# Phase 1 of an attention and expert kernel: a doubled spectrum buffer, a split transform, one tap on ScalarE and a second bank for the turned rows

### What does this kernel compute?

```python
def attn(x):                                     # x: (8, 1024, 128)
    chunks = x.reshape(B, nc, C, D)              # C = 64 rows, 16 chunks
    Xh = jnp.fft.rfft(chunks, axis=2)            # 33 frequencies
    X_low, X_high = Xh[:, :, :4], Xh[:, :, 4:]
    A_low = complex(attention(X_low.real), attention(X_low.imag))   # 16 heads, block causal softmax
    H_r = gelu(causal_conv7(X_high.real, dw_r)) @ pw_r.T            # 7 taps along the frequencies
    H_i = gelu(causal_conv7(X_high.imag, dw_i)) @ pw_i.T
    g = sigmoid(chunks.mean(axis=2) @ gate_w.T)
    A_high = complex(H_r * g, H_i * g) + X_high
    return irfft(concat(alpha * A_low + (1 - alpha) * X_low, A_high), n=C)
x = layernorm(x + attn(x))
x = layernorm(x + moe(x))                        # 8 experts, the two with the largest distances to a centroid
```

### What was edited?

XF gets a second half and the parity of the step chooses it, so that the loop is written out by two; ScalarE's copy of spectrum t now waits only for the taps of t-2. TensorE does one half of the transform ahead of the turned probabilities and the other half behind them, and ScalarE's copies follow that order. Tap 0 of the imaginary convolution becomes a scaled copy on ScalarE. VectorE does taps 2 to 6 of it in one go after the residual, and none between the pieces of the softmax. The second half of the turned rows goes to bank 0 and no longer waits for the first to be emptied; both copies of turned rows come after both exponentials. A one-column Exp without input of this step is put ahead of them. The inverse's copies (Vs) alternate with the exponentials.

```diff
         xres = sb("xres", [P, TB, D])
         x1s = sb("x1s", [P, TB, D])
-        XF = sb("XF", [P, NC, C])
-        XR, XI = XF[:, :, 0:FR], XF[:, :, FR:C]
+        spare = sb("spare", [P, 1])
+        XF = sb("XF", [P, 2, NC, C])
         XL = sb("XL", [P, 2, 2, LT])
...
         def steps(eng, step, tail):
-            step(0, True, False, False)
-            step(1, True, True, False)
-            step(2, True, True, True)
-            with eng.Fori(3, B) as s_:
-                step(s_, True, True, True)
+            step(0, True, False, False, 0)
+            step(1, True, True, False, 1)
+            step(2, True, True, True, 0)
+            step(3, True, True, True, 1)
+            with eng.Fori(2, B // 2) as s_:
+                step(2 * s_, True, True, True, 0)
+                step(2 * s_ + 1, True, True, True, 1)
             tail()
...
         @block.tensor
         def _(pe):
-            def transform(t, T):
+            def transform(t, T, halves):
...
                 if T:
                     pe.wait_ge(s["vg_done"], 2 * (t - 1))
-                for h in range(2):
+                for h in halves:
                     for j in range(4):
...
             pe.wait_ge(s["const_in"], 32)
-            transform(0, False)
+            transform(0, False, range(2))
             pe.wait_ge(s["raw_in"], 32)
...
             pe.wait_ge(s["prep_cp"], 11)
-            def step(t, X, Y, T):
+            def step(t, X, Y, T, par):
                 def turned(h):
-                    pe.wait_ge(s["x1t_ev"], 2 * (t - 2) + h)
                     for j in range(4):
-                        mm = pe.transpose(ps[:, 7, j * P:(j + 1) * P], x1s[:, 4 * h + j, :], ident)
+                        mm = pe.transpose(ps[:, (7, 0)[h], j * P:(j + 1) * P], x1s[:, 4 * h + j, :], ident)
                     mm.then_inc(s["t_done"], 1)
-                if Y and not T:
-                    transform(t, T)
                 if Y:
+                    transform(t, T, range(0, 1))
...
                             mm = pe.transpose(ps[:, 2 + i, k * P:(k + 1) * P], Pb[:, i * NKV + k, :, :].rearrange("p h k -> p (h k)"), ident)
                         mm.then_inc(s["pt_done"], 1)
-                if T:
-                    transform(t, T)
                 if Y:
+                    transform(t, T, range(1, 2))
...
                         mm.then_inc(s["vt_done"], 1)
                 if T:
                     turned(1)
...
                     if Y and X and isinstance(t, int):
                         pe.wait_ge(s["ct_zero"], 1)
-                    pe.wait_ge(s["x1t_ev"], 2 * (t - 1))
                     for j in range(TB):
+                        if j % 4 == 0:
+                            pe.wait_ge(s["x1t_ev"], 2 * (t - 2) + j // 4 + 1)
                         mm = pe.matmul(ps[:, 7, j * C:(j + 1) * C], x1T[:, j, :], cT[:, :], start=True, stop=True)
...
             act.dma_start(cs[0:HD + NC, c1["mq"][0]:], g["cst1"][0:HD + NC, c1["mq"][0]:]).then_inc(s["mask_in"], 16)
-            def spectrum(t):
-                for h in range(2):
-                    act.wait_ge(s["dft_done"], 2 * t + h + 1)
-                    act.wait_ge(s["conv_done"], 2 * t)
-                    nc.scalar.activation(XF[:, 8 * h:8 * h + 8, :].rearrange("p c f -> p (c f)"), ps[:, h, :], ACT.Copy).then_inc(s["xr_ev"], 1)
+            def spectrum(t, T, par, h):
+                act.wait_ge(s["dft_done"], 2 * t + h + 1)
+                if T:
+                    act.wait_ge(s["conv_done"], 2 * (t - 1))
+                nc.scalar.activation(XF[:, par, 8 * h:8 * h + 8, :].rearrange("p c f -> p (c f)"), ps[:, h, :], ACT.Copy).then_inc(s["xr_ev"], 1)
             for h in range(2):
-                act.wait_ge(s["dft_done"], h + 1)
-                nc.scalar.activation(XF[:, 8 * h:8 * h + 8, :].rearrange("p c f -> p (c f)"), ps[:, h, :], ACT.Copy).then_inc(s["xr_ev"], 1)
+                spectrum(0, False, 0, h)
+            def first_tap(t, par, first):
+                act.wait_ge(s["xr_ev"], 2 * (t + 1))
+                if not first:
+                    act.wait_ge(s["gelu_done"], 2 * t)
+                nc.scalar.activation(YI[:, :, :], XF[:, par, :, FR + LOW - 1:C], ACT.Copy, scale=dw[:, 1, KS - 1:KS]).then_inc(s["tap_done"], 1)
             act.wait_ge(s["dw_in"], 48)
...
             nc.scalar.activation(cn[:, :, :].rearrange("p a e -> p (a e)"), ps[:, 0, 0:2 * E], ACT.Copy).then_inc(s["prep_cp"], 1)
-            def step(t, X, Y, T):
+            def step(t, X, Y, T, par):
                 def turned(h):
...
                     act.wait_ge(s["t_done"], 2 * (t - 2) + h + 1)
                     act.wait_ge(s["r_done"], t - 2)
-                    nc.scalar.activation(x1T[:, 4 * h:4 * h + 4, :].rearrange("p j m -> p (j m)"), ps[:, 7, :], ACT.Copy).then_inc(s["x1t_ev"], 1)
+                    nc.scalar.activation(x1T[:, 4 * h:4 * h + 4, :].rearrange("p j m -> p (j m)"), ps[:, (7, 0)[h], :], ACT.Copy).then_inc(s["x1t_ev"], 1)
...
                     nc.scalar.activation(G[:, i, :, 0:2 * n], y[:, :, :].rearrange("p (j c) f -> p j (c f)", c=2), ACT.Gelu).then_inc(s["gelu_done"], 1)
-                if Y and not T:
-                    spectrum(t)
+                if Y:
+                    spectrum(t, T, par, 0)
                 if Y:
...
                             act.wait_ge(s["ot_done"], 2 * (t - 1))
                         nc.scalar.activation(PT[:, i, :, :].rearrange("p k m -> p (k m)"), ps[:, 2 + i, :], ACT.Copy).then_inc(s["pt_ev"], 1)
-                if T:
-                    spectrum(t)
                 if Y:
+                    spectrum(t, T, par, 1)
                     gelu(t - 1, 1, not T)
...
                         nc.scalar.activation(VB[q0:q0 + HD, :, :, d, :], ps[q0:q0 + HD, 7, :].rearrange("p (i k e) -> p i k e", i=2, k=NKV),
                                              ACT.Copy).then_inc(s["v_ev"], 1)
+                    first_tap(t, par, not Y)
                 if T:
...
                     e = bass.ds(t, 1)
                     nc.scalar.activation(wts[:, e, 0:2 * HF].rearrange("p a h -> p (a h)"), st[:, 0:2 * HF], ACT.Copy).then_inc(s["whi_done"], 1)
+                if X:
+                    act.wait_ge(s["prep_al"], 2)
+                    if Y:
+                        act.wait_ge(s["unread"], t)
+                    nc.scalar.activation(spare[:, :], al[:, :], ACT.Exp).then_inc(s["unread"], 1)
                 def softmax(i):
...
                     nc.scalar.activation(Sb[:, i, :, :], Sb[:, i, :, :], ACT.Exp, scale=1.0 / 8).then_inc(s["exp_done"], 1)
-                if X:
-                    softmax(0)
-                if T:
-                    turned(0)
-                if Y:
-                    for h in range(2):
+                for h in range(2):
+                    if Y:
                         act.wait_ge(s["vt_done"], 2 * (t - 1) + h + 1)
...
                             act.wait_ge(s["z_done"], 2 * (t - 1))
                         nc.scalar.activation(Vs[:, 4 * h:4 * h + 4, :].rearrange("p j d -> p (j d)"), ps[:, 2 + h, :], ACT.Copy).then_inc(s["vs_ev"], 1)
+                    if X:
+                        softmax(h)
                 if T:
+                    turned(0)
                     turned(1)
-                if X:
-                    softmax(1)
                 if X:
...
                 dve.wait_ge(s["prep_cst"], 7)
-            def conv(t, i, first, taps):
-                y, x, n, off = ((YR, XR, HR, LOW), (YI, XI, HI, LOW - 1))[i]
+            def conv(t, par, i, first, taps):
+                y, n, off = ((YR, HR, LOW), (YI, HI, FR + LOW - 1))[i]
                 for k in taps:
                     m = n - k
-                    src = x[:, :, off:off + m]
+                    src = XF[:, par, :, off:off + m]
                     w = dw[:, i, KS - 1 - k:KS - k]
...
                         v.tensor_scalar(y[:, :, :], src, w, None, ALU.mult).then_inc(s["conv"], 1)
                     else:
-                        dve.wait_ge(s["conv"], 14 * t + 7 * i + k)
+                        if i and k == 1:
+                            dve.wait_ge(s["tap_done"], t + 1)
+                        else:
+                            dve.wait_ge(s["conv"], 13 * t + 6 * i + k)
                         ins = v.scalar_tensor_tensor(out=y[:, :, k:n], in0=src, scalar=w, in1=y[:, :, k:n], op0=ALU.mult, op1=ALU.add)
                         ins.then_inc(s["conv"], 1)
                 if KS - 1 in taps:
-                    dve.wait_ge(s["conv"], 14 * t + 7 * i + 7)
+                    dve.wait_ge(s["conv"], 13 * t + 6 * i + 7)
                     dve.sem_inc(s["conv_done"], 1)
...
                             ins = v.tensor_copy(XL[:, i, d, :].rearrange("p (c f) -> p c f", f=LOW)[:, :, i:LOW],
-                                                (XR, XI)[i][:, :, 0:LOW - i]).then_inc(s["xl_done"], 1)
+                                                XF[:, par, :, i * FR:i * FR + LOW - i]).then_inc(s["xl_done"], 1)
```

(14 more changed lines are left out.)

### What does the profiler show before the change?

One profiled execution on the slowest core, in us unless ns is written; L12 is line 12 of the kernel. 1 busy time (PEld: TensorE's weight loads), 2 busy tenths in 40 slices (PEclk: granted clock), 3 DMA queues, 4 the chain that ended last, 5 costly groups with the idle time before them and its releaser, 6 DMA issues.

```text
span 559.8 us, 13552 instructions
## 1 busy us (share of the span) xinstructions
PE 502.2 (90%) x3988; PEld 478.3 (85%) x3988; DVE 363.6 (65%) x1045; ACT 349.8 (62%) x746; POOL 289.5 (52%) x423
## 2 busy tenths in 40 slices
PE   4777989989989876999999999999999999999990
PEld 4665977977977665899999999999999999999980
DVE  3778798888888899733334465564646455666763
ACT  3465788788788567455555556566575756755551
POOL 0152545635635544454444446767676767654453
PEclk9879999999999965799999999999999999999996
DMA  8340164155253014110000001111111111100000
GB/s 225 123 125 15 51 170 128 55 154 132 64 142 108 2 46 53 25 27 17 22 16 22 16 22 26 36 35 36 35 36 36 36 35 35 35 21 16 21 30 28
DMA packets 47183, 31.56 MB, mean 56 GB/s; under 512 B 12123, under 2 KB 44710, under 8 KB 47126
## 3 DMA queue, kind: packets, MB, share of 16 engines
q1 hardware_dynamic: 42214, 21.77, 15.2%
q0 software_dynamic: 4096, 8.66, 5.7%
q10 hardware_dynamic: 816, 0.41, 0.3%
HBM read 22.13 MB, written 8.69 MB: 55 GB/s over the span
## 4 chain that ended last, share of the span: by engine, by line
PE 55%; DVE 4%; issue 1%; DMA 1%; ACT 1%; POOL 0%; DVEq 0%; ACTq 0%; POOLq 0%
PE ps L1657 26%; PE ps L1682 18%; PE ps L1672 9%; PE ps L1666 1%; DVE xT L1313 1%; DMA xs<-rows_dram,idx 1%; PE ps L1239 1%; POOL out_dram L1618 0%; DVE xs L1862 0%; ACT xs L1734 0%; DVEq L1587 0%; PE ps L1498 0%; ACT xT L1232 0%; DVE prod L1281 0%; DVE R L1287 0%
## 5 line engine op out<-in xcount | busy, mean ns | idle before, releaser
L1657 PE MATMUL ps<-wts,xh 128*128 x620 | 153.5, 330 | 0.1
L1847 DVE TENSOR_TENSOR h<-ps,sg 128x684 f32<-128x684 f32 x78 | 67.5, 866 | 82.9 <-PE ps L1657 75.1
L1635 POOL TENSOR_TENSOR xl<-xT,xh 127x128 fp32r<-127x128 f32 x155 | 68.0, 457 | 98.2 <-ACT xh L1751 92.2
L1682 PE MATMUL ps<-w2s,hT 115*128 (+1 forms) x930 | 116.5, 274 | 0.3 <-DVE xs L1862 0.3
L1682 PEld LDWEIGHTS ps<-w2s,hT 115*128 115x128 f32 (+1 forms) x930 | 109.9, 191 | 0.6 <-issue 0.6
L1657 PEld LDWEIGHTS ps<-wts,xh 128*128 128x128 f32 x620 | 103.9, 189 | 0.5 <-issue 0.3
L1764 ACT ACTIVATE sg<-ps 128x684 f32<-128x684 f32 x78 | 57.6, 739 | 67.2 <-PE ps L1657 67.2
L1657 PE MATMUL ps<-wts,xl 128*128 x310 | 99.1, 320 | 0.0
L1773 ACT ACTIVATE hT<-ps 114x768 f32<-114x768 f32 x78 | 62.9, 807 | 56.4 <-PE ps L1672 56.4
L1862 DVE SCALAR_TENSOR_TENSOR xs<-ps,xs 128x128 f32 x155 | 54.4, 351 | 54.9 <-PE ps L1682 37.7
L1618 POOL DMA_INDIRECT out_dram<-xs,idx x64 | 62.8, 982 | 25.8 <-issue 17.4
(11 more groups left out here) (291 smaller groups left out, 840.2 us busy)
## 6 DMA issues: line engine op xcount, KB each, us to landing
xt<-_attn_hidden_states_dram SPq DMA_DIRECT2D x8, 512.0 KB, 6.1
xres<-_attn_hidden_states_dram SPq DMA_DIRECT2D x7, 512.0 KB, 5.2
rows_dram<-x1s SPq DMA_DIRECT2D x7, 512.0 KB, 3.7
w2s<-in_L_ffn_W_dram SPq DMA_DIRECT2D x8, 171.0 KB
st<-in_L_ffn_Wg_dram SPq DMA_DIRECT2D x8, 171.0 KB, 2.3
st<-in_L_ffn_W_dram SPq DMA_DIRECT2D x8, 171.0 KB, 2.4
stl<-in_L_ffn_Wg_dram SPq DMA_DIRECT2D x8, 171.0 KB, 3.3
stl<-in_L_ffn_W_dram SPq DMA_DIRECT2D x8, 171.0 KB, 3.9
```

Source lines behind the costliest of these rows:

```text
L1635: v.tensor_tensor(xl[0:D - 1, i % 2, u, :], xT[0:D - 1, bass.ds(off[u], P)], xh[0:D - 1, i % 2, u, :].bitcast(F32), ALU.subtract).then_inc ...
L1657: mm = pe.matmul(ps[:, 2 * w + u, 0:HF], a[:, t % 2, u, :], wflat[:, bass.ds(w1[u] + (b + w * HF), HF)], start=(k == 0), stop=(k == 2))
L1682: mm = pe.matmul(ps[:, low(t) + u, 0:D], hT[0:n, t % 2, u, k, :], w2flat[0:n, bass.ds(w1[2 + u] + k * D, D)], start=(k == 0), stop=(k == 2))
L1847: v.tensor_tensor(h[:, t % 2, 0:units(t), :], ps[:, 2:2 + units(t), 0:HF], sg[:, 0:units(t), :], ALU.mult).then_inc(s["h_done"], 1)
```

### How long did it take before?

| | before |
|---|---|
| median of 3 runs | 563.54 us (560.66 to 565.66) |
| profiled execution, time | 561.65 us |
| profiled execution, span | 559.8 us |
| TensorE busy in the span | 502.2 us |
| VectorE busy | 363.6 us |
| ScalarE busy | 349.8 us |
| GpSimd busy | 289.5 us |
| last three full stretches of phase 1 (97 to 164 us of the span), TensorE / VectorE / ScalarE busy | 61.57 / 58.70 / 54.60 us |
| one tap on VectorE (L837), mean | 0.64 us (YR), 0.63 us (YI) |

### What was expected?

The prediction took a VectorE-TensorE loop, paced by the second exponential, as the bound: -0.74 - 0.9 + 1.7 - 0.3, about -0.25 us a step, 1.5 to 2 us over seven, giving 561.5 us (range 556.0 to 565.5).

### Faster or slower?

New time over old: 1.0129, so slower.

| | before | change |
|---|---|---|
| median | 563.09 us (560.66 to 565.66, 4 runs) | 568.85 us (568.25 to 572.99, 4 runs) |
| ratio to before | 1 | 1.0129 (95% interval 1.0095 to 1.0164) |
| profiled execution, span | 559.8 us | 566.7 us |
| TensorE / VectorE / ScalarE busy | 502.2 / 363.6 / 349.8 us | 511.2 / 363.4 / 356.1 us |

The kernel became slower: the medians differ by 5.8 us, or 1.0%, and the ratio says 1.3%, with an interval that excludes 1. Timed again beside the kernel before in a later series, it gave 567.52 us against 561.72, a ratio of 1.0098 (1.0069 to 1.0126). VectorE does eight operations fewer, and its busy sum is the same.

What follows compares the result with a forecast made beforehand.

Steps and rivals of the forecast that it cites:

- where the tap stands in a settled step: VectorE, settled step: tap 0 (0.86 us) leaves ahead of the 1.05 us wait for scores, only making that wait longer.
- TensorE's two waits: TensorE, settled step: waits of 1.33 us between turned-row halves and 0.36 us ahead of the turned probabilities both go.
- half a transform to the front of the step: TensorE, settled step: half a transform ahead of the turned probabilities takes away the 0.36 us wait there.
- what the three taps behind the softmax buy: VectorE, settled step: second exponential ends about 0.9 us earlier, but 1.7 us of taps follow that used to precede.
- The sum of a step: Along the second exponential, said to set VectorE's pace: -0.74 - 0.9 + 1.7 - 0.3, about -0.25 us a step.
- the wait for the spectrum gone: VectorE-TensorE loop, settled step: the loop gains the 0.74 us wait for the spectrum.
- a faster second exponential: ScalarE, settled step: by its new order the second exponential ends about 0.9 us earlier than before (138.71).
- the second sum follows at once: VectorE, settled step: the second sum follows the second exponential at once, -0.3 us.
- a gain that the forecast itself had named: TensorE, settled step: projections can start about 0.4 us closer behind XL.
- The forecast's named way to a slower time: ScalarE's added tap and Exp delay the exponentials 0.6 us a step more than counted: about 567 us; slower by over 1%, 0.08.

### Why was the prediction wrong?

The forecast was 561.5 us (556.0 to 565.5), a gain of 1.5 to 2 us. The change measured 568.85 us, 1.0129 of the kernel before, and 567.52 us (1.0098) when it was timed again.

**The main cause of the slower time: step 0's first imaginary tap on ScalarE.** It stands there behind the copies of the projections and starts at 22.97 us. VectorE waits 5.76 us for it with the mask's casts still to make, so the scores start 3.5 us late (25.50 for 22.01 us) and take 3.68 us for 2.00 at a lower granted clock. With the tap of step 0 alone back on VectorE the kernel took 561.9 us, level with the kernel before (ratio 1.0003, 0.9974 to 1.0032) and 5.6 us under the change's 567.52. With the batch load issued early in both kernels the same edit gave 3.7 us (563.42 to 559.75), and this tap added to the kernel before, in all steps, cost 2.5 us (564.38 for 561.88). So the sign is shown three times, and the size lies between 2.5 and 5.6 us. The forecast priced a settled step, put the tap there at nothing, and multiplied by seven. It never walked step 0, where there is no earlier batch to fill VectorE's time. This is the first step that failed.

It isn't all that went wrong. In the kernel that is level with the kernel before, five settled steps still take 112.5 us for 107.4; a shorter start (65.8 us for 69.5) makes up for most of that. The settled steps lose by the two causes marked wrong below.

**Right: where the tap stands in a settled step.** The forecast said that its 0.86 us on VectorE lie ahead of a wait for the scores. The wait grew from 1.05 to 1.46 us in one settled step compared with another, and with this tap alone moved in the kernel before, five settled steps took 107.5 us for 107.4.

**Right, but no gain in the change as it is: TensorE's two waits.** The forecast said that TensorE's wait between the turned rows (1.33 us) and the one ahead of the turned probabilities (0.36 us) would go. They did, but a larger one came ahead of the first half of the transform, for the next batch.

**Wrong: the loads were not in the sum.** The forecast moved half a transform to the front of the step and took its input as there. Its load is issued behind the rows and the residual's load, and TensorE waited 1.66, 2.04 and 0.99 us for it in three successive steps. Behind the first two the granted clock fell from 1.00 to 0.50, its lower level of 1.2 GHz, in stretches where it had been 1.00 before, and these two steps took 23.9 us each, for 21.7 to 21.9 in the other three. The Trainium skill, page "TensorE: Matmul & The Clock Gate", section "What's actually happening", says that "the default state is throttled, and activity releases the throttle"; by that rule a wait can cost TensorE twice, while it lasts and in the matmuls behind it. The trace agrees behind these two waits, with 12 matmuls in two microseconds at 0.50 and 19 in the next two at 0.94; but no fall followed waits of 1.17 to 1.54 us for the low frequencies (XL) in the kernel with the load issued early. With the load issued ahead of the residual's, and nothing else, the kernel took 563.42 us, 4.1 less than the change, and no settled step was below a clock of 1.00. How much of the 4.1 us is the load's isn't settled: the five steps gave back 0.9 to 2.1 us, and most of the start's part came ahead of the first load that had moved. With step 0's tap on VectorE in both kernels, the early load gave 2.2 us (561.90 to 559.75).

**Wrong in size: what the three taps behind the softmax buy.** The sum of a step was -0.74 us (the wait for the spectrum gone), -0.9 (a faster second exponential), +1.7 (the taps) and -0.3 (the second sum follows at once), about -0.25. In the kernel with the two other causes mended, the way from the maxima to the next XL is 11.92 us, for 10.99 before, and so +0.93. The residual starts only 0.26 us sooner behind the maxima (5.77 us for 6.03), where the forecast had 0.9 and 0.3: the second exponential does end about 0.9 us sooner behind XL, but VectorE then waits 0.33 us for exponentials and 0.77 us for the residual's load, which was in no term. Behind the residual the three taps cost 2.02 us (6.15 us to XL, and 4.13 with the taps put back), and 0.83 us went with the wait for the spectrum and what stands beside it (4.96 before). A step takes 22.1 us (110.6 / 5), for 21.5 before and about 21.2 in the forecast. Putting the three taps back there took the kernel from 559.75 to 553.91 us. In the change as it is the same edit gives 2.7 us (564.82), as the late batch load then holds the step.

The sum also left out a gain that the forecast itself had named, 0.4 us by which the projections would start closer behind XL. From XL to the maxima it is 10.18 us in the kernel with the two causes mended, for 10.46 before, a gain of 0.28.

So the three costs overlap, and none is the whole story. Step 0's tap is the largest that can be undone alone; with the other two mended, the three taps are worth more (5.8 us). The change's other parts together (two spectrum buffers, a transform in halves, the second bank, the order on ScalarE) are worth a gain: with all three causes mended they beat the kernel before by 1.3% (0.9803 to 0.9937), though one tap a step is on ScalarE in that kernel as well, in all steps but step 0. That kernel also has its batch load issued earlier than the kernel before; the early load was not tried in the kernel before, but there TensorE never waited for a batch in the settled steps. The parts were not tried one by one. The forecast's named way to a slower time, exponentials delayed by ScalarE's added work, did not happen.

### What carries over to other kernels?

Price the first pass of a loop by itself: work moved to another engine lands behind whatever that engine's stream holds there, and what stands behind the new wait in the old stream waits too. When a stage is moved to the front, look at the issue order of its loads, since a load that landed just in time is now late. Small operations between dependent pieces fill waits. Gathered in one place behind them they can add their full length to the chain: three taps added 2.02 us a step there and won 0.26 ahead of it, and cost 5.8 us over the kernel here.

### What was not expected of the hardware?

- The granted clock of the start differs between profiles ahead of anything that an edit changed: from 18 to 20 us it was 0.50 in the kernel before and in both profiles of the change, and 1.00 with only a later load moved. Step 0's tap was worth 5.6 us against the change timed again, but 3.7 us between two kernels whose profiles both have 1.00 there.
- The length of one wait of TensorE did not decide whether the clock fell. Waits for a batch of 1.66 and 2.04 us in a step of the change were followed by stretches of 0.50, and so was one of 0.96 us in the change with the taps put back; one of 0.99 us in the change was not. Waits of 1.33 us in every settled step before, and of 1.17 to 1.54 us for XL with the load issued early, never were.
- The load of the residual is issued at 118.17 us in a settled step of the change, and VectorE's wait for it ends at 124.03: 5.9 us for 512 KB with two other transfers beside it. The median from issue to landing in the whole profile is 5.5 us.
